# A vision tower's Mamba stage: two of three convolution tiles on VectorE straight from PSUM, the x product in another bank, and the second direction's copies one unit later

## The chip, the cores and the metric

The kernel runs on all eight cores of one Trainium2 chip. Each core takes eight of the 64 images; the cores do not exchange data. The time is that of the slowest core, in microseconds. In what follows PE is TensorE, DVE is VectorE, ACT is ScalarE, POOL is GpSimd and SP is the engine that issues DMAs.

## The reference, cut to what matters

Five layers run one after the other: a tokenizer with a deformable convolution, a bidirectional Mamba layer, an attention layer with an MLP, a second attention, and a mixture of experts. The change lies in the Mamba layer alone:

```python
def _mamba(h, in_w, conv_w, conv_b, xproj_w, dt_w, dt_b, A_log, Dp, out_w):
    xz = h @ in_w.T
    u, z = jnp.split(xz, 2, axis=-1)
    up = jnp.pad(u, ((0, 0), (D_CONV - 1, 0), (0, 0)))
    uc = conv_b + sum((conv_w[:, k] * up[:, k:k + Ls, :] for k in range(D_CONV)))
    u = jax.nn.silu(uc)
    dbl = u @ xproj_w.T
    dt, Bm, Cm = dbl[..., :DT_RANK], dbl[..., DT_RANK:DT_RANK + D_STATE], dbl[..., DT_RANK + D_STATE:]
    delta = jax.nn.softplus(dt @ dt_w.T + dt_b)
    A = -jnp.exp(A_log)
    def step(hst, ins):
        d_t, B_t, C_t, u_t = ins
        dA = jnp.exp(d_t[..., None] * A)
        hst = dA * hst + (d_t * u_t)[..., None] * B_t[:, None, :]
        y = jnp.einsum('bds,bs->bd', hst, C_t)
        return (hst, y)
    ...
    y = ys.transpose(1, 0, 2) + u * Dp
    return (y * jax.nn.silu(z)) @ out_w.T
fwd = _mamba(h, *params)
bwd = jnp.flip(_mamba(jnp.flip(h, 1), *params), 1)
```

## The kernel before, in words

A core holds 288 tokens (8 images of 36 positions, TOK). The 384 inner channels are three tiles k = 0, 1, 2 of 128 partitions, so a whole activation is 128 x 864. All is fp32. Each engine's program is one Python function that issues its instructions in order; semaphores join them, and nothing reorders them, so the order of the work is the order of the code.

**Head of the layer.** PE multiplies the input (in-product, L1086) for tile 0 into a bank of mb_hs, for tiles 1 and 2 into the two banks of mb_free (in_banks). DVE copies tiles 0 and 2 to SBUF as u_pre (L1326), ACT copies tile 1 (L1192). The causal convolution of four taps is done by PE for tiles 0 and 1 (`conv`, L1005: four matmuls with diagonal weights, each in two passes, so eight records a tile) and by DVE for tile 2 (`own_conv`, L1317 and L1320: four instructions, reading u_pre). ACT applies SiLU in the order 0, 2, 1 (`silu`, L1130). PE forms the x product in that order (`xproj`, L1014) into bank halves[3] of mb_hs. DVE copies its first twelve rows (`dt_rows`, L1266), ACT, after loading the table for exp and log, the 32 rows B and C (`rows`, L1143). PE then runs the three dt matmuls (L1027) with three one-row broadcasts between them (`first_row`, L1041: B of units 0 and 1, C of unit 0), and after them the 12 column pieces of the gate product (`gates`, L1047). Meanwhile ACT and DVE compute delta and du.

**Units.** A unit n is one state of one direction: 16 forward (0 to 15), 16 backward. ACT writes the decays exp(delta A) of a unit into one of two PSUM tiles mb_hs (`decays`, L1186), POOL writes bu = du B (L1256), DVE runs the scan (L1299) and multiplies by C (`times_c`, L1307; for every third unit POOL does it, L1242), and PE adds the product into mb_ps_y with identity weights (`total`, L1067). Unit 1, 4, 7 ... are POOL's; the others (`own`) are DVE's. DVE has two buffers mb_prod: its third product (unit 3) waits until PE has added the first (unit 0). Call that product c3 and that addition total(0).

**Second direction's convolution.** PE runs it inside the first units: `other_conv(k)` (L1005 again, into mb_free) after the gates have been copied out by ACT (`copy_gates`, L1134, after the decays of unit 0). ACT copies each result out (`copy_conv(k)`, L1138), after the decays of units 1, 2 and 3. On PE the three other_conv stand ahead of total(0), and on ACT a copy stands ahead of the next unit's decays.

Of the kernel before, what the change touches and what calls it, by code (L numbers as in the profile page):

```python
# [31 lines left out]
KS = 4  # L32
# [48 lines left out]
DT = D_INNER // P  # L81
# [9 lines left out]


POOL_LAG = 3
SILU_ORDER = (0, 2, 1)

# [773 lines left out]
def mamba(nc, weights, R, ident, bcD, later_weights, diags):  # L871
# [7 lines left out]
    with ExitStack() as ctx:  # L879
# [20 lines left out]
        ps_y = m.ps("ps_y", [P, 2 * BANK])  # L900
# [25 lines left out]
        def by_image(t):  # L926
            return t.rearrange("p (i q) -> p i q", q=POS)
# [3 lines left out]
        conv_banks = halves[0:3]  # L931
        free_banks = [free[:, b * BANK:(b + 1) * BANK] for b in range(2)]
        in_banks = [halves[3], *free_banks]
        x_banks = [halves[3], free_banks[1]]
        out_banks = [*free_banks, halves[0]]
        DIR1 = 1 + DT

# [59 lines left out]
        def _(pe):  # L997
            def conv(d, k, bank):
                o, x = by_image(bank[:, 0:TOK]), by_image(u_pre[:, k, :])
                for j in range(KS):  # L1000
                    if d == 0:
                        to, of = o[:, :, j:POS], x[:, :, 0:POS - j]
                    else:
                        to, of = o[:, :, 0:POS - j], x[:, :, j:POS]
                    last = pe.matmul(to, diag[:, k, KS - 1 - j, :], of, start=j == 0, stop=j == KS - 1)  # L1005
                return last
# [28 lines left out]
            def first_row(n):  # L1035

                _, bank, row = first_rows[n]
                pe.wait_ge(x_copied, 1)
                pe.wait_ge(dt_copied, 1)
                pick = ident[B_ROW:XP, B_ROW + row:B_ROW + row + 1].to_broadcast([XP - B_ROW, P])  # L1040
                pe.matmul(bank, pick, dbl[0][B_ROW:XP, :], start=True, stop=True).then_inc(row_mm, 1)  # L1041

            def gates():
                for k in range(DT):
                    for a, b in pieces(k):
                        for h in range(2):
                            last = pe.matmul(free[:, a:b], W_in["w"][:, h, (DT + k) * P:(DT + k + 1) * P],  # L1047
                                             featT[:, h, a - k * TOK:b - k * TOK], start=h == 0, stop=h == 1)
                last.then_inc(item_mm, 1)
# [37 lines left out]
                                     start=h == 0, stop=h == 1)  # L1087
                last.then_inc(u_mm, 1)
            pe.wait_ge(diags.ready, 1)
            for k in range(DT - 1):  # L1090
                pe.wait_ge(u_copied[k], 1)
                conv(0, k, conv_banks[k]).then_inc(conv_mm, 1)
            pe.wait_ge(*W.ready)
            xproj(0)
            dt_(0)
# [26 lines left out]
        @run_on(nc.scalar)  # L1122
        def _(act):
            def silu(k):
                if k == DT - 1:
                    act.wait_ge(tap_done, KS)
                else:
                    act.wait_ge(conv_mm, k + 1)
                src = u[0][:, k, :] if k == DT - 1 else conv_banks[k][:, 0:TOK]
                act.activation(u[0][:, k, :], src, ACT.Silu, bias=conv_b[:, k:k + 1]).then_inc(silu_done, 1)  # L1130

            def copy_gates():
# [3 lines left out]
            def copy_conv(k):  # L1136
                act.wait_ge(item_mm, 2 + k)
                act.activation(u[1][:, k, :], free_banks[k % 2][:, 0:TOK], ACT.Identity, bias=conv_b[:, k:k + 1]  # L1138
                               ).then_inc(item_copied, 1)
# [69 lines left out]
            for n in range(UNITS):  # L1209
                if n == 1:  # L1210
                    act.wait_ge(row_copied, 3)
                decays(n)
                if n == 0:
                    copy_gates()
                if 1 <= n <= DT:
                    copy_conv(n - 1)
                if n == 6:

                    act.wait_ge(item_copied, 1 + DT)
                    act.activation(u[1][:], u[1][:], ACT.Silu).then_inc(silu_done, 1)  # L1220
# [41 lines left out]
        def _(dve):  # L1262
# [46 lines left out]

            def own_conv(k):  # L1310

                o, x = by_image(u[0][:, k, :]), by_image(u_pre[:, k, :])
                dve.wait_ge(u_copied[k], 1)
                for j in range(KS):
                    to, of, tap = o[:, :, j:POS], x[:, :, 0:POS - j], W["taps"][:, k, KS - 1 - j:KS - j]
                    if j == 0:
                        dve.tensor_scalar(to, of, tap, None, ALU.mult).then_inc(tap_done, 1)  # L1317
                    else:
                        dve.wait_ge(tap_done, j)
                        dve.scalar_tensor_tensor(out=to, in0=of, scalar=tap, in1=to, op0=ALU.mult, op1=ALU.add  # L1320
                                                 ).then_inc(tap_done, 1)

            dve.wait_ge(*W.ready)
            for k in (0, 2):
                dve.wait_ge(u_mm, k + 1)
                dve.tensor_copy(u_pre[:, k, :], in_banks[k][:, 0:TOK]).then_inc(u_copied[k], 1)  # L1326
            own_conv(DT - 1)
            dt_rows(0)
            dve.wait_ge(a_exp, 1)
            dve.tensor_scalar(a_neg[:], a_log[:], -1.0, None, ALU.mult).then_inc(a_done, 1)  # L1330
# [1119 lines left out]
```

## Time and profile before

| what | us |
|---|---|
| median of 3 runs (333.69 to 337.07) | 334.94 |
| the profiled execution, its own time | 333.79 |
| its span on the slowest core (core 2) | 332.4 |
| spans of the eight cores | 329.1 to 332.4 |
| between span and time of the profiled execution | 1.4 |
| Mamba layer on core 2, from the in-product to the last scans | 91 to 196 |

The times in the rows are of core 2 from its first instruction, unless a group names another core. The granted clock is 1.00 at 2.4 GHz and 0.50 at 1.2 GHz.

### The profile page before, as it was taken

The numbers are of one execution on the slowest core, as the hardware profiler recorded it, in microseconds if no ns is written. First come the engines' busy times: TensorE is split into PE (matmuls) and PEld (weight loads), VectorE is DVE, ScalarE is ACT, GpSimd is POOL, SyncE is SP. The second block draws the span as 40 slices with busy tenths as digits, with TensorE's granted clock in tenths as the row PEclk, the third lists the DMA queues.
The fourth block names the chain that finished last, engine by engine and source line by source line (L and its number), as shares of the span: only waits on it lengthen the run. The fifth ranks groups of instructions, "written<-read, shape, count | busy, mean of one in ns | idle before, by whom it ended". The sixth has DMA issues, their size and how long they took to land. (4 is left out here: it accounts for less than half of the span.)

```text
span 332.4 us, 4992 instructions; the slowest of 8 cores (329.1 to 332.4 us)
## 1 busy us (share of the span) xinstructions
PE 281.9 (85%) x1824; PEld 202.2 (61%) x1824; DVE 232.2 (70%) x398; ACT 159.2 (48%) x320; POOL 108.1 (33%) x81
## 2 busy tenths in 40 slices
PE   8998869799698997877755686998898988999997
PEld 7456659598666753443322245777786667777665
DVE  0759999691537699999999975193805776269651
ACT  1859975800168578654444532634261345343120
POOL 1000000000024999959999902530300640000000
PEclk9959979999797699995999999999999999799999
DMA  6835980000004997497996000010000010000000
GB/s 139 202 89 122 215 196 29 26 27 6 2 0 55 200 248 207 87 185 188 179 237 163 0 0 0 2 21 10 1 2 0 0 23 9 0 1 2 0 0 27
DMA packets 19367, 24.11 MB, mean 73 GB/s; under 512 B 6567, under 2 KB 16062, under 8 KB 19216
## 3 DMA queue, kind: packets, MB, share of 16 engines
q1 hardware_dynamic: 19344, 23.81, 31.2%
q8 instruction: 14, 0.23, 0.3%
q14 instruction: 9, 0.07, 0.1%
HBM read 23.00 MB, written 0.33 MB: 70 GB/s over the span
## 5 line engine op out<-in xcount | busy, mean ns | idle before, releaser
L1256 POOL TENSOR_TENSOR mb_bu<-mb_du,mb_b_row 128x864 f32<-128x864 f32 x31 | 61.6, 2021 | 3.9 <-DVE mb_du L1282 3.9
L1067 PE MATMUL mb_ps_y<-mb_prod,ident 128*128 128x512 f32 (+1 forms) x88 | 39.9, 583 | 21.0 <-DVE mb_prod L1307 20.9
L1299 DVE TENSOR_TENSOR_SCAN mb_hs<-mb_hs,mb_bu 128x864 f32<-128x864 f32 x22 | 42.9, 1949 | 3.5 <-ACT mb_hs L1186 3.5
L1067 PEld LDWEIGHTS mb_ps_y<-mb_prod,ident 128*128 128x128 f32 x88 | 16.2, 201 | 43.1 <-DVE mb_prod L1307 30.9
L431 PE MATMUL tok_ring<-tok_wts,tok_stem_pt 120*32 120x432 f32 (+1 forms) x240 | 35.6, 561 | 2.3 <-DVE tok_wts L667 2.3
L432 PE MATMUL tok_ring<-tok_wts,tok_stem_pt 120*32 120x144 f32 (+1 forms) x240 | 33.5, 298 | 0.0
L1186 ACT ACTIVATE mb_hs<-mb_free,mb_a_neg 128x288 f32<-128x288 f32 x48 | 20.1, 472 | 24.0 <-DVE mb_prod L1307 20.9
L798 POOL TENSOR_TENSOR R<-R,mb_x 96x576 f32<-96x576 f32 x1 | 1.4, 1397 | 90.3 <-ACT mb_x L778 90.3
L432 PEld LDWEIGHTS tok_ring<-tok_wts,tok_stem_pt 120*32 120x32 f32 (+1 forms) x240 | 27.3, 115 | 3.0
L667 DVE TENSOR_TENSOR tok_wts<-tok_wts,tok_coords_b 120x2880 f32<-120x2880 f32 (+3 forms) x12 | 25.9, 2158 | 0.4
L1186 ACT ACTIVATE mb_hs<-mb_delta,mb_a_neg 128x288 f32<-128x288 f32 x48 | 21.7, 493 | 8.0 <-DVE mb_prod L1307 6.0
L2097 PE MATMUL exp_ps<-ahead_eln_feat,w_exp_w 96*128 96x288 f32 x96 | 24.7, 411 | 0.2 <-DVE exp_hh L2248 0.2
L542 ACT ACTIVATE tok_wts<-tok_coords_b,tok_pix_xy 120x576 f32<-120x576 f32 x35 | 24.8, 770 | 0.0
L1307 DVE TENSOR_TENSOR mb_prod<-mb_hs,mb_c_row 128x864 f32<-128x864 f32 x22 | 23.3, 1057 | 0.8
L2097 PEld LDWEIGHTS exp_ps<-ahead_eln_feat,w_exp_w 96*128 96x128 f32 x96 | 17.8, 190 | 6.4 <-issue 1.2
L1242 POOL TENSOR_TENSOR mb_prod_p<-mb_kept,mb_c_row 128x864 f32<-128x864 f32 x10 | 20.2, 2021 | 0.3 <-DVE mb_kept L1299 0.2
L1299 DVE TENSOR_TENSOR_SCAN mb_kept<-mb_hs,mb_bu 128x864 f32<-128x864 f32 x10 | 19.5, 1947 | 0.4 <-POOL mb_bu L1256 0.4
L431 PEld LDWEIGHTS tok_ring<-tok_wts,tok_stem_pt 120*32 120x32 f32 (+1 forms) x240 | 15.5, 112 | 3.1 <-DVE tok_wts L667 3.1
L663 DVE TENSOR_SCALAR tok_wts<-tok_wts 120x2880 f32<-120x2880 f32 (+3 forms) x12 | 13.8, 1154 | 4.4 <-ACT tok_wts L542 4.4
L1067 PE MATMUL mb_ps_y<-mb_prod_p,ident 128*128 128x512 f32 (+1 forms) x40 | 16.3, 530 | 0.0
L2176 ACT ACTIVATE exp_h<-exp_ps,w_exp_b 128x288 f32<-128x288 f32 (+1 forms) x14 | 6.2, 496 | 16.9 <-PE exp_ps L2097 16.9
L468 PE MATMUL tok_ps_dcn<-tok_w_dcn,tok_sampled 128*96 128x192 f32 x72 | 12.3, 328 | 0.7 <-ACT tok_sampled L549 0.7
(410 smaller groups left out, 579.0 us busy)
## 6 DMA issues: line engine op xcount, KB each, us to landing
mb_c_row<-bc_scratch SPq DMA_DIRECT2D x31, 144.0 KB, 8.1
mb_b_row<-bc_scratch SPq DMA_DIRECT2D x30, 144.0 KB, 6.4
tok_coords_b<-offset_scratch SPq DMA_DIRECT2D x7, 540.0 KB, 8.6
w_exp_w<-in_e_w SPq DMA_DIRECT2D x6, 384.0 KB
tok_w_dcn<-in_dcn_w SPq DMA_DIRECT2D x1, 1152.0 KB, 9.6
w_mlp_w<-in_ffn_w SPq DMA_DIRECT2D x2, 576.0 KB
tok_patches<-in_patches SPq DMA_DIRECT2D x6, 168.0 KB, 4.7
w_inp_w<-in_in_w SPq DMA_DIRECT2D x1, 576.0 KB
```

The costliest lines, as they stand in the source:

```text
L431: pe.matmul(out[c * QUAD:(c + 1) * QUAD, 0:MAIN], lhs, w[0:rows, k, 0:MAIN], start=k == 0, stop=k == KT - 1)
L432: last = pe.matmul(out[CHUNKS * QUAD:P, c * REST:(c + 1) * REST], lhs, w[0:rows, k, MAIN:SMP], start=False, stop=k == KT - 1 and c == CHUN ...
L542: last = act.activation(y.rearrange("p (h s) -> p h s", h=2) if n == 0 else y, src, ACT.Abs, bias=pix_xy[:, 1 + k:2 + k])
L663: dve.tensor_scalar(y[:, a:b, :], y[:, a:b, :], 1.0, 1.0, ALU.min, ALU.subtract).then_inc(haty_done, 1)
L667: dve.tensor_tensor(w, w, coords_b[:, n, 1, :].unsqueeze(1).to_broadcast([PT, b - a, SMP]), ALU.mult).then_inc(wts_done, 1)
L1067: last = pe.matmul(ps_y[:, at_cols], ident[:], flat(x)[:, at_cols], start=n == 0, stop=n == UNITS - 1)
L1186: last = act.activation(hs[n % HS_RING][:, k * TOK:(k + 1) * TOK], (delta, delta1)[d][:, k, :], ACT.Exp, scale=a_neg[:, k, s:s + 1])
L1242: pool.tensor_tensor(prod_p[i % 2][:], kept[i % 2][:], c_row[n % ROW_RING][:].unsqueeze(1).to_broadcast([P, DT, TOK]), ALU.mult).then_inc( ...
L1256: pool.tensor_tensor(bu[n % RING][:], du[d][:], b_row[n % ROW_RING][:].unsqueeze(1).to_broadcast([P, DT, TOK]), ALU.mult).then_inc(bu_done, 1)
L1299: dve.tensor_tensor_scan(o, a, x, 0.0, ALU.mult, ALU.add).then_inc(scan_done, 1)
L1307: dve.tensor_tensor(prod[i % 2][:], hs[n % HS_RING][:, 0:YCOLS].rearrange("p (k t) -> p k t", t=TOK), c_row[n % ROW_RING][:].unsqueeze(1). ...
L2097: last = pe.matmul(bank[g][0:rows(q), 0:TOK], lhs, featT[:, h, :], start=h == 0, stop=h == 1)
```

## The change: what it does

DVE now convolves tiles 0 and 2 (OWN_CONV) and reads the in-product from PSUM; the copies of these tiles to u_pre follow after both convolutions and serve only the second direction. PE keeps the convolution of tile 1 alone. SiLU and the x product go in the order 0, 1, 2. The x product moves to a bank of mb_ps_y, as halves[3] is read longer. PE waits for the late copies ahead of first_row(2) and ahead of the gates. ACT's three copies of the second direction come one unit later, after the decays of units 2, 3 and 4.

```diff
-SILU_ORDER = (0, 2, 1)
+SILU_ORDER = (0, 1, 2)
+OWN_CONV = (0, 2)
...
-        x_banks = [halves[3], free_banks[1]]
+        x_banks = [ps_y[:, 0:BANK], free_banks[1]]
...
+                if n == 2:
+                    pe.wait_ge(u_copied[0], 1)
...
             def gates():
+                for k in (1, 2):
+                    pe.wait_ge(u_copied[k], 1)
...
-            for k in range(DT - 1):
-                pe.wait_ge(u_copied[k], 1)
-                conv(0, k, conv_banks[k]).then_inc(conv_mm, 1)
+            pe.wait_ge(u_copied[1], 1)
+            conv(0, 1, conv_banks[1]).then_inc(conv_mm, 1)
...
-                if 1 <= n <= DT:
-                    copy_conv(n - 1)
+                if 2 <= n < 2 + DT:
+                    copy_conv(n - 2)
...
-                o, x = by_image(u[0][:, k, :]), by_image(u_pre[:, k, :])
-                dve.wait_ge(u_copied[k], 1)
+                o, x = by_image(u[0][:, k, :]), by_image(in_banks[k][:, 0:TOK])
+                at = KS * OWN_CONV.index(k)
+                dve.wait_ge(u_mm, k + 1)
...
-            for k in (0, 2):
-                dve.wait_ge(u_mm, k + 1)
+            for k in OWN_CONV:
+                own_conv(k)
+            for k in OWN_CONV:
                 dve.tensor_copy(u_pre[:, k, :], in_banks[k][:, 0:TOK]).then_inc(u_copied[k], 1)
-            own_conv(DT - 1)
```

On DVE, from the end of the layer norm to the copy of the dt rows, there stood (mb_u is the convolution's result, w_scn_taps its weights, mb_hs and mb_free the PSUM banks of the in-product):

```order
L758 TENSOR_SCALAR mb_feat<-mln_ps_t,w_mln_gb 96x288
L1326 COPY mb_u_pre<-mb_hs 128x288
L1326 COPY mb_u_pre<-mb_free 128x288
L1317 TENSOR_SCALAR mb_u<-mb_u_pre,w_scn_taps 128x288
L1320 SCALAR_TENSOR_TENSOR mb_u<-mb_u_pre,w_scn_taps,mb_u 128x8x35
L1320 SCALAR_TENSOR_TENSOR mb_u<-mb_u_pre,w_scn_taps,mb_u 128x8x34
L1320 SCALAR_TENSOR_TENSOR mb_u<-mb_u_pre,w_scn_taps,mb_u 128x8x33
L1266 COPY mb_dbl<-mb_hs 12x288
```

And now, on the same engine at the same place:

```order
L759 TENSOR_SCALAR mb_feat<-mln_ps_t,w_mln_gb 96x288
L1322 TENSOR_SCALAR mb_u<-mb_hs,w_scn_taps 128x288
L1325 SCALAR_TENSOR_TENSOR mb_u<-mb_hs,w_scn_taps,mb_u 128x8x35
L1325 SCALAR_TENSOR_TENSOR mb_u<-mb_hs,w_scn_taps,mb_u 128x8x34
L1325 SCALAR_TENSOR_TENSOR mb_u<-mb_hs,w_scn_taps,mb_u 128x8x33
L1322 TENSOR_SCALAR mb_u<-mb_free,w_scn_taps 128x288
L1325 SCALAR_TENSOR_TENSOR mb_u<-mb_free,w_scn_taps,mb_u 128x8x35
L1325 SCALAR_TENSOR_TENSOR mb_u<-mb_free,w_scn_taps,mb_u 128x8x34
L1325 SCALAR_TENSOR_TENSOR mb_u<-mb_free,w_scn_taps,mb_u 128x8x33
L1332 COPY mb_u_pre<-mb_hs 128x288
L1332 COPY mb_u_pre<-mb_free 128x288
L1270 COPY mb_dbl<-mb_ps_y 12x288
```

Four instructions of a convolution are added, all eight read PSUM, and both copies have moved behind them.

On ACT, in the first units, there stood the copy of the gates, the decays of a unit (three instructions) and the copies of the second direction's convolution in turn:

```order
L1134 ACTIVATE mb_z_gate<-mb_free 128x864
L1186 ACTIVATE mb_hs<-mb_delta,mb_a_neg 128x288 x3
L1138 ACTIVATE mb_u<-mb_free,w_scn_cols 128x288
L1186 ACTIVATE mb_hs<-mb_delta,mb_a_neg 128x288 x3
L1138 ACTIVATE mb_u<-mb_free,w_scn_cols 128x288
L1186 ACTIVATE mb_hs<-mb_delta,mb_a_neg 128x288 x3
L1138 ACTIVATE mb_u<-mb_free,w_scn_cols 128x288
```

And now:

```order
L1138 ACTIVATE mb_z_gate<-mb_free 128x864
L1190 ACTIVATE mb_hs<-mb_delta,mb_a_neg 128x288 x6
L1142 ACTIVATE mb_u<-mb_free,w_scn_cols 128x288
L1190 ACTIVATE mb_hs<-mb_delta,mb_a_neg 128x288 x3
L1142 ACTIVATE mb_u<-mb_free,w_scn_cols 128x288
L1190 ACTIVATE mb_hs<-mb_delta,mb_a_neg 128x288 x3
L1142 ACTIVATE mb_u<-mb_free,w_scn_cols 128x288
```

The decays of units 1 and 2 now follow each other, and every copy stands behind one unit more.

On PE, from the in-product to the x product (four taps of a tile are the rows 128x288 to 128x8x33), there stood:

```order
L1086 MATMUL mb_free<-mb_feat,w_inp_w 128x288 x4
L1005 MATMUL mb_hs<-mb_u_pre,diag_taps 128x288
L1005 MATMUL mb_hs<-mb_u_pre,diag_taps 128x8x35
L1005 MATMUL mb_hs<-mb_u_pre,diag_taps 128x8x34
L1005 MATMUL mb_hs<-mb_u_pre,diag_taps 128x8x33
L1005 MATMUL mb_hs<-mb_u_pre,diag_taps 128x288
L1005 MATMUL mb_hs<-mb_u_pre,diag_taps 128x8x35
L1005 MATMUL mb_hs<-mb_u_pre,diag_taps 128x8x34
L1005 MATMUL mb_hs<-mb_u_pre,diag_taps 128x8x33
L1014 MATMUL mb_hs<-mb_u,w_scn_w_x 64x288 x3
```

And now:

```order
L1091 MATMUL mb_free<-mb_feat,w_inp_w 128x288 x4
L1006 MATMUL mb_hs<-mb_u_pre,diag_taps 128x288
L1006 MATMUL mb_hs<-mb_u_pre,diag_taps 128x8x35
L1006 MATMUL mb_hs<-mb_u_pre,diag_taps 128x8x34
L1006 MATMUL mb_hs<-mb_u_pre,diag_taps 128x8x33
L1015 MATMUL mb_ps_y<-mb_u,w_scn_w_x 64x288 x3
```

One tile's convolution is gone from PE, and the x product is written to mb_ps_y.

## Rows read from the trace of the kernel before

**Rows 1.** Spans of two cores and their mean granted clock.

```profile
core 2: 332.4 us, clock 0.948
core 3: 332.1 us, clock 0.959
```

**Rows 2.** Timeline of core 2, the head of the layer: start, duration, instruction, idle before it.

```profile
92.56 0.46 DVE L1326 COPY mb_u_pre<-mb_hs 128x288 f32<-128x288 f32 x1 [1.42 <-PE mb_hs L1086]
...
94.22 3.89 PE L1005 MATMUL mb_hs<-mb_u_pre,diag_taps 128*128 128x288 f32 x16
...
94.91 0.37 DVE L1317 TENSOR_SCALAR mb_u<-mb_u_pre,w_scn_taps 128x288 f32<-128x288 f32 x1
95.32 1.58 DVE L1320 SCALAR_TENSOR_TENSOR mb_u<-mb_u_pre,w_scn_taps,mb_u 128x280 f32<-128x280 f32 x3
96.29 0.50 ACT L1130 ACTIVATE mb_u<-mb_hs,w_scn_cols 128x288 f32<-128x288 f32 x1 [1.06 <-PE mb_hs L1005]
96.93 0.54 ACT L1130 ACTIVATE mb_u<-mb_u,w_scn_cols 128x288 f32<-128x288 f32 x1
...
98.04 1.67 PE L1014 MATMUL mb_hs<-mb_u,w_scn_w_x 128*64 128x288 f32 x6
98.15 0.50 ACT L1130 ACTIVATE mb_u<-mb_hs,w_scn_cols 128x288 f32<-128x288 f32 x1 [0.68 <-PE mb_hs L1005]
...
99.96 0.40 ACT L1143 ACTIVATE mb_dbl<-mb_hs 32x288 f32<-32x288 f32 x1
```

**Rows 3.** Timeline of core 2, first broadcast matmul, gates, and an operation that reads PSUM.

```profile
100.41 0.50 PE L1041 MATMUL mb_ps_y<-mb_dbl,ident 32*128 32x288 f32 x1
...
102.06 5.46 PE L1047 MATMUL mb_free<-mb_feat,w_inp_w 96*128 96x288 f32 x16
...
103.54 0.46 DVE L1270 SCALAR_TENSOR_TENSOR mb_delta<-mb_hs,mb_delta 128x288 f32<-128x288 f32 x1
```

**Rows 4.** Core 2 by microsecond: PE, PEld, DVE, ACT, POOL busy, then the granted clock.

```profile
99.00:100.00 1.00, 0.71 (x3) 0.14 (x1) 0.26 (x1) 0.99 (x2) 0.00 (x0) 1.00 0.00 0
...
103.00:104.00 1.00, 1.00 (x5) 0.87 (x4) 0.95 (x3) 0.97 (x4) 0.33 (x1) 0.60 0.88 18
...
113.00:114.00 1.00, 1.00 (x5) 0.77 (x4) 0.00 (x0) 1.00 (x4) 1.00 (x1) 0.78 1.05 307
```

**Rows 5.** Timeline of core 2, the first units up to the gates' copy and conv(1,0).

```profile
107.56 0.89 ACT L1134 ACTIVATE mb_z_gate<-mb_free 128x864 f32<-128x864 f32 x1 [0.71 <-PE mb_free L1047]
108.35 1.34 ACT L1186 ACTIVATE mb_hs<-mb_delta,mb_a_neg 128x288 f32<-128x288 f32 x3
...
108.51 4.04 PE L1005 MATMUL mb_free<-mb_u_pre,diag_taps 128*128 128x288 f32 x8 [0.98 <-ACT mb_z_gate L1134]
...
109.92 1.95 DVE L1299 TENSOR_TENSOR_SCAN mb_kept<-mb_hs,mb_bu 128x864 f32<-128x864 f32 x1
```

**Rows 6.** Timeline of core 2, units 2 and 3: copy, scan, total(0) on PE, c3.

```profile
112.59 0.50 ACT L1138 ACTIVATE mb_u<-mb_free,w_scn_cols 128x288 f32<-128x288 f32 x1 [2.90 <-PE mb_free L1005]
...
114.36 1.97 DVE L1299 TENSOR_TENSOR_SCAN mb_hs<-mb_hs,mb_bu 128x864 f32<-128x864 f32 x1 [2.50 <-ACT mb_hs L1186]
...
116.62 1.61 PE L1067 MATMUL mb_ps_y<-mb_prod,ident 128*128 128x512 f32 x4
...
119.32 1.06 DVE L1307 TENSOR_TENSOR mb_prod<-mb_hs,mb_c_row 128x864 f32<-128x864 f32 x1
```

**Rows 7.** Timeline of core 3: its gates and its second direction on PE.

```profile
100.43 3.41 PE L1047 MATMUL mb_free<-mb_feat,w_inp_w 96*128 96x288 f32 x16
...
106.08 8.79 PE L1005 MATMUL mb_free<-mb_u_pre,diag_taps 128*128 128x288 f32 x24 [2.24 <-ACT mb_z_gate L1134]
```

**Rows 8.** The clock of core 3, columns as in Rows 4.

```profile
105.00:106.00 1.00, 0.00 (x0) 0.00 (x0) 0.69 (x1) 1.00 (x3) 1.00 (x2) 0.61 0.67 218
...
112.00:113.00 1.00, 1.00 (x6) 0.85 (x5) 1.00 (x1) 0.00 (x0) 1.00 (x1) 0.98 1.05 236
```

**Rows 9.** Core 2 in the middle of the layer, columns as in Rows 4.

```profile
130.00:140.00 10.00, 9.65 (x30) 4.65 (x29) 9.93 (x8) 6.25 (x14) 9.73 (x6) 1.00 0.40 92
```

More of the change, by code:

```diff
@@ L1124, in silu @@
             def silu(k):
-                if k == DT - 1:
-                    act.wait_ge(tap_done, KS)
-                else:
-                    act.wait_ge(conv_mm, k + 1)
-                src = u[0][:, k, :] if k == DT - 1 else conv_banks[k][:, 0:TOK]
+                if k in OWN_CONV:
+                    act.wait_ge(tap_done, KS * (OWN_CONV.index(k) + 1))
+                else:
+                    act.wait_ge(conv_mm, 1)
+                src = u[0][:, k, :] if k in OWN_CONV else conv_banks[k][:, 0:TOK]
                 act.activation(u[0][:, k, :], src, ACT.Silu, bias=conv_b[:, k:k + 1]).then_inc(silu_done, 1)
@@ L1318, in own_conv @@
                     else:
-                        dve.wait_ge(tap_done, j)
+                        dve.wait_ge(tap_done, at + j)
                         dve.scalar_tensor_tensor(out=to, in0=of, scalar=tap, in1=to, op0=ALU.mult, op1=ALU.add
```

## The prediction

> **What bounds the kernel now.** I read the list of cores first: core 2 sets the time with a span of 332.4, core 3 is 0.3 behind it [rows 1]. The change lies in the Mamba layer, so I went to its timeline and not to the chain of the whole program. In the head of the layer PE is the engine that the others wait for. It runs two convolutions in 3.89 (94.22 to 98.11) and then the x product in 1.67, to 99.71 [rows 2]; DVE's own convolution (95.32 + 1.58 = 96.90) and its SiLU (96.93) are done long before. Beside PE there is ACT: its third SiLU starts at 98.15, 0.04 after PE's second convolution, and its copy of B and C follows at 99.96, that is 1.31 after that SiLU has ended, behind a table load [rows 2]. The first broadcast matmul on PE starts at 100.41, 0.05 after this copy [rows 3]. So the head ends on ACT, with PE's x product close by.
>
> In the first units DVE has one long wait: the scan of unit 2 (114.36) came after 2.50 idle, for the decays on ACT [rows 6]. ACT in turn had stood 2.90 for PE with the copy at 112.59 ahead of those decays [rows 6]. PE was late for two reasons: the second direction's convolution can start only when the gates are copied out (107.56 + 0.89, start 108.51 [rows 5]), and it runs at half clock. Eight records took 3.89 / 2 = 1.95 in the head and take 4.04 here [rows 2, 5]. The granted clock of core 2 is 1.00 at 99, falls to 0.50 at about 103.2 (0.60 over that microsecond) and is back at about 113.44 (0.78) [rows 4]. Before the fall PE had idled from 99.71 to the dt matmuls, then run matmuls of 13 and 32 rows and the first of the gates [rows 2, 3, 4]. After this place DVE is busy 9.93 of 10, POOL 9.73 [rows 9]: a microsecond won on DVE here moves the rest of the layer and, as the later layers wait for it, the end.
>
> **The change, the head.** PE loses one convolution, 1.95: tile 1 runs from 94.22 to 96.17. DVE starts at 92.56, where the copy of tile 0 stood. The first instruction of a convolution from PSUM is not in the trace: 0.37 from SBUF, and a copy from the same bank takes 0.46 [rows 2]. I take 0.46, as it is the same bank and shape, and 0.04 to the next. The other three take 1.58 from SBUF [rows 2]; one of this kind that reads PSUM takes 0.46 instead of 0.53 [rows 3]. I take 0.53, since its pattern is the same. So 2.08 for a tile: 94.64 and 96.72. Bounds: 0.37 + 0.04 + 3 x 0.48 = 1.85 a tile, end 96.26; and with 0.09 (0.46 less 0.37) added to each from-SBUF duration, about 2.4 a tile, end 97.4.
>
> A copy from PSUM (0.46) beside the same kind of instruction from SBUF (0.37) shows a price for PSUM, and the pair 0.46 and 0.53 shows none [rows 2, 3]. The Trainium skill, VectorE: DVE Perf Modes, section "Rules for kernel authors", advises to copy PSUM to SBUF first where many operations follow, and the section on the TRN2 errata of the same page gives 120 cycles fixed for a PSUM source against 58 for SBUF at 0.96 GHz. That is an estimate of 0.065 per instruction; on the six instructions that I priced as from SBUF it makes 0.39, and by it the forecast below would be about 334.8.
>
> SiLU 0 is ready early. SiLU 1 follows PE by 0.12 as now (96.17, so 96.29 to 96.79), SiLU 2 starts at 96.83, and its input is ready at 96.72; it takes 0.54 (source in SBUF, [rows 2]) and ends at 97.37 instead of 98.65. The table load and the copy follow, so B and C are there 1.28 earlier and the first broadcast starts at 99.13. If DVE ends at 97.4, the gain is 0.7. The x product ends at 97.37 + 0.03 + 1.67 / 3 = 97.96. DVE's two late copies (2 x 0.49, to 97.70) lie ahead of the dt copy, under SiLU 2 and this product; without that cover they would cost up to 0.98. PE's new waits for these copies are met at 97.70, well before the gates and the third broadcast. The other bank costs nothing: the broadcast that overwrites it waits for both of its readers already. The stores of B and C by SP start 1.28 earlier.
>
> **The change, the units.** ACT runs the decays of units 1 and 2 without the copy between. Unit 2 can then start right after unit 1's scan, 109.92 + 1.95 = 111.9, so the wait of 2.50 is gone. If nothing else held it, this and the head would give 2.50 + 1.28 = 3.8. What is late next is PE. The copies of unit 0's product wait for nothing new, but c3 on DVE needs total(0), which stands on PE behind all three convolutions: it runs from 116.62 to 118.23, and c3 starts at 119.32 [rows 6]. There are 1.1 of slack; as DVE gains more than PE, c3 becomes PE's.
>
> **PE's clock decides.** Work on PE, in microseconds at full clock: from the first broadcast (100.41) to the end of the gates (102.06 + 5.46 = 107.52 [rows 3]) 2.79 before the fall and 4.32 / 2 after it, 4.95. From the start of the second direction (108.51 [rows 5]) to the end of total(0) (118.23) 4.93 / 2 before the rise and 4.79 after, 7.26. Between them 0.99 for the copy of the gates. The trace of before does not show where the clock will fall once PE has one convolution less. Between 96.2 and 99.1 PE keeps only the x product, in pieces that wait for SiLU, a gap, and the dt matmuls. Before, that thinner stretch began at 99.7. So I put the fall early, at 99.8; its late bound is core 3, where PE ran all gates at full clock in 3.41 and the clock fell at 105.2, after they had ended [rows 7, 8]. The rise I put at 113.8: it came 4.9 after the start of the second direction on core 2, and 6.0 after it on core 3 [rows 5, 4, 7, 8], which gives 114.3 and more, while 113.44 is the time of now.
>
> Then: 0.67 of the 4.95 at full clock, 4.28 x 2 = 8.56, gates end at 108.36 (now 107.52). The second direction starts at 109.35. Till 113.8 it does 2.23 of 7.26; the other 5.03 end at 118.83. c3 starts at about 118.9 instead of 119.32: **0.4 gained**. DVE alone would have been there earlier: decays of unit 1 end at 108.40 + 0.79 + 1.34 = 110.53, its scan at 112.5, and c3 comes 4.96 after the scan of unit 2 (114.36 to 119.32), at 117.5. The moved copy lies behind conv(1,0), 109.35 + 4.04 = 113.4; with its 0.50 and the decays' 1.34 unit 3 is ready at 115.3, and DVE needs it at 115.5. So the copies cost nothing, by a hair; were they later, c3 would still be PE's.
>
> Core 3, which has its fall late now, gains nothing by an early fall and is 0.3 behind: one more reason not to go past 0.4. The profiled execution took 333.79 with a span of 332.4, 1.15 below the median; 0.4 less is 333.4 for it, and **334.5** for the median of 334.94.
>
> **Rivals.** *The clock falls after the gates, as on core 3.* Gates end at 99.13 + 1.65 + 3.41 = 104.19; ACT is then still at the decays of unit 0, so the second direction starts 2.24 later, as there [rows 7], at 106.43. On core 3 its three convolutions took 8.79 and total(0) some 1.4 more, so c3 starts near 116.7; with a shorter low stretch it is DVE's, at 115.5. Gain 2.6 to 3.8, take 3.0: 331.9. For it speaks that core 3 came through the same narrow matmuls at full clock; against it, that core 2 did not, and that the change takes PE work out just ahead.
>
> *The fall moves with the work*, to 103.2 - 1.28 = 101.9. All of PE comes 1.28 earlier, total(0) ends at 116.95 if the rise moves too, at 117.6 if not. Gain 1.7 to 2.3, take 2.0: 332.9.
>
> *Slower: the rise comes late as well.* The stretch at half clock grows at its end by as much as at its head (3.4, to 116.9), because the second direction starts 0.84 later than now. Each later microsecond costs 0.5: from a rise after 114.7 on, c3 is later than now. At 116.9 total(0) ends at 109.35 + 7.55 + 3.48 = 120.4, 1.1 lost: 336.1. Against it: full-size matmuls then run without a gap from 109.35, as they did before the rise at 113.44.
>
> *The change doesn't do what it says*: DVE's convolutions from PSUM last so long that SiLU 2 waits for them. Above 97.6 as their end the head gains under 0.5, and with the early fall the time is 335.0. For it: no row of this very form.
>
> **How the numbers follow.** The early fall 0.52; the fall after the gates 0.18; the fall that moves with the work 0.17; the late rise 0.10; long convolutions 0.03. The three runs of before spread by 3.4, so I add about 0.9 on either side: from 331.9 - 0.9 to 336.1 + 0.3, **331.0 to 336.4**. Over 1% (3.35, about what a measurement can tell from no change) faster needs 331.6: half of the late fall (0.09), a fifth of the moved fall (0.03) and a tenth of the early one (0.05) by the spread of the runs, 0.17. Slower by over 1% needs 338.3, which only a rise far later than in the rival gives, or the spread: 0.06. Within 1%: 0.77.
>
> **What would show it.** In the profile after: eight DVE instructions from PSUM, ending near 96.7; B and C copied at about 98.7; no wait of 2.5 before the scan of unit 2; the granted clock down at about 99.8, gates of over 6 us; and DVE waiting about 1.4 for PE ahead of c3. I am wrong if the gates take 3.4 at full clock (then the gain is near 3), or if the time changes outside this layer, where shifted work can meet the clock otherwise.

## The result: about 3.1 us faster, with the gates at full clock

| what | us |
|---|---|
| after, median of 20 runs (330.29 to 341.73) | 333.0 |
| before, 20 runs beside them | 336.06 |
| ratio after / before, 95% interval | 0.9908 [0.9879, 0.9936] |
| profiled execution of after, its span on core 2 | 333.09, 331.8 |

The ratio is worth 3.1 us (0.0092 x 336.06). I had forecast 0.4, and the step on which that hung failed: the clock did not fall early. What came is the first rival, whose gain I had taken as 3.0. That 333.0 lies inside 331.0 to 336.4 was luck: the range was drawn around the rivals, this one included, and the forecast itself rested on the step that failed.

In some executions the cores of one die, or of both, run at a lower granted clock and take some per cent longer; ratios and means over executions leave these out, and of e5's profile only the other six cores are read, since cores 0 and 1 show a mean clock of 0.891 and 0.892.

Below, "+" is time from the first in-product matmul of the Mamba layer on the same core (91.23 before, 93.75 after, both on core 2), since the cores begin the layer at different times.

**The head.** DVE on core 2 of after; columns as in [rows 2], whose DVE and ACT lines these answer.

```profile
95.07 0.52 DVE L1322 TENSOR_SCALAR mb_u<-mb_hs,w_scn_taps 128x288 f32<-128x288 f32 x1 [1.43 <-PE mb_hs L1091]
95.62 1.57 DVE L1325 SCALAR_TENSOR_TENSOR mb_u<-mb_hs,w_scn_taps,mb_u 128x280 f32<-128x280 f32 x3
97.11 0.51 DVE L1322 TENSOR_SCALAR mb_u<-mb_free,w_scn_taps 128x288 f32<-128x288 f32 x1
97.66 1.57 DVE L1325 SCALAR_TENSOR_TENSOR mb_u<-mb_free,w_scn_taps,mb_u 128x280 f32<-128x280 f32 x3
```

The form that was in no row of before costs 0.52 for the first tap and 1.57 for the other three: 2.04 from one tile to the next (95.07 to 97.11), where I had put 2.08. ACT on the same core:

```profile
98.80 0.50 ACT L1134 ACTIVATE mb_u<-mb_hs,w_scn_cols 128x288 f32<-128x288 f32 x1 [0.51 <-PE mb_hs L1006]
99.26 0.54 ACT L1134 ACTIVATE mb_u<-mb_u,w_scn_cols 128x288 f32<-128x288 f32 x1
99.82 1.28 ACT L1199 ACT_TABLE_LOAD   x1
101.11 0.40 ACT L1147 ACTIVATE mb_dbl<-mb_ps_y 32x288 f32<-32x288 f32 x1
```

The chain is the one of before, SiLU, table load, copy of B and C, only sooner. PE on core 2, to set beside [rows 3, 5, 6]:

```profile
101.57 0.50 PE L1044 MATMUL mb_ps_y<-mb_dbl,ident 32*128 32x288 f32 x1
...
103.21 3.41 PE L1052 MATMUL mb_free<-mb_feat,w_inp_w 96*128 96x288 f32 x16
108.82 7.48 PE L1006 MATMUL mb_free<-mb_u_pre,diag_taps 128*128 128x288 f32 x24 [2.19 <-ACT mb_z_gate L1138]
116.13 1.61 PE L1072 MATMUL mb_ps_y<-mb_prod,ident 128*128 128x512 f32 x4
```

The first broadcast comes at +7.82 instead of +9.18, 1.36 earlier. The gates take 3.41 instead of 5.46 [rows 3], as on core 3 of before [rows 7]; in after this is so on all eight cores. PE then waits 2.19 for ACT, also as on that core. The granted clock says why (windows of core 2: PE busy and count, granted clock, DMA share, GB/s; compare [rows 4]):

```profile
107.00:108.00 1.00, 0.00 (x0) 1.00 1.01 122
108.00:109.00 1.00, 0.18 (x1) 0.86 0.69 222
109.00:110.00 1.00, 1.00 (x3) 0.50 0.40 145
...
112.00:113.00 1.00, 1.00 (x5) 0.93 0.86 227
```

It falls near 108.7, when PE has stood idle for two microseconds after the gates, and is back at 112.1: 3.4 at half clock (1.2 GHz), where seven cores of before had 10.2 (+11.7 to +22) and core 3 had 6.8. And DVE in the units, beside [rows 6]:

```profile
112.89 1.94 DVE L1303 TENSOR_TENSOR_SCAN mb_hs<-mb_hs,mb_bu 128x864 f32<-128x864 f32 x1
114.86 1.06 DVE L1311 TENSOR_TENSOR mb_prod<-mb_hs,mb_c_row 128x864 f32<-128x864 f32 x1
115.84 1.95 DVE L1303 TENSOR_TENSOR_SCAN mb_hs<-mb_hs,mb_bu 128x864 f32<-128x864 f32 x1
117.88 1.06 DVE L1311 TENSOR_TENSOR mb_prod<-mb_hs,mb_c_row 128x864 f32<-128x864 f32 x1
```

Unit 2's scan no longer waits (2.50 before), and c3 (117.88) follows unit 3's scan by 0.1, with PE's total(0) ended at 117.75: of the wait for PE at most 0.15 is left on any core. c3 stands at +24.1, against +28.1: 4.0 won in the layer, and 3.8 to 4.2 on seven cores (core 3: 3.1). At the layer's end (mb_y, below) 2.9 to 4.1 of it are left, the least on core 4.

**Where about one microsecond of it went.** The spans of all cores in after [rows 1]:

```profile
core 0: 325.3 us, clock 0.974
core 1: 326.3 us, clock 0.974
core 2: 331.8 us, clock 0.957
core 3: 325.8 us, clock 0.974
core 4: 331.5 us, clock 0.949
core 5: 326.8 us, clock 0.974
core 6: 329.0 us, clock 0.962
core 7: 324.3 us, clock 0.974
```

The mean span is 327.6, 3.5 under that of before (331.1), but the slowest core sets the time, and two cores stand out. From the first multiplication by the gates (mb_y, at the end of the layer) to the last instruction, five cores take 133.5 to 133.7, core 6 135.05, core 2 135.5 and core 4 136.7. Core 2 also began the layer late, at 93.75 where the other seven began at 88.2 to 91.0, and core 4 lost 1.2 inside the layer, behind a wait of DVE for the DMA of a C row:

```profile
121.64 1.06 DVE L1311 TENSOR_TENSOR mb_prod<-mb_hs,mb_c_row 128x864 f32<-128x864 f32 x1 [1.75 <-DMA mb_c_row<-bc_scratch]
```

In the stretch from mb_y to the end core 4 and core 5 do the same work; two windows of core 4, 29 and 31 us after its mb_y:

```profile
224.00:226.00 2.00, 1.66 (x35) 0.92 0.01 1
226.00:228.00 2.00, 2.00 (x8) 0.50 0.04 8
```

and on core 5, whose mb_y came 1.6 earlier:

```profile
224.00:226.00 2.00, 2.00 (x23) 1.00 0.00 0
226.00:228.00 2.00, 2.00 (x14) 1.00 0.00 0
```

On core 4 the clock falls and stays low for 10 us, on core 5 it does not. Ahead of this PE waits 1.88 us on core 4, and 1.96 on core 5, for the DMA of the second pair of values of the first attention (core 4):

```profile
224.34 0.26 PE L1504 MATMUL fat_ps_c<-val_spread,fat_probT 108*64 108x51 f32 x1 [1.88 <-DMA val_spread<-val_plain]
```

So a falling clock is an issue twice: inside the layer, and in the later layers, where it makes some cores longer than others. It does so in before too: there five of the eight cores have a fall in this stretch, here three, and the stretch takes 134.7 in the mean of the cores, here 134.4. This pair of profiles therefore does not show later layers that got longer. Over the executions the mean span of the cores is 328.1 in after and 330.6 to 331.0 in the runs of before beside the experiments, 2.5 to 2.8 apart, where the cores have won 3.6 on average at mb_y.

### The profile page after: what moved, and what is told of

It reads as the page before. It is cut to its first block and busy times, and to the rows that moved or that the text cites. A ratio compares the mean times of both kernels' runs of the same rounds, so it can differ in the third digit from the quotient of the medians.

```text
span 331.8 us, 4981 instructions; the slowest of 8 cores (324.3 to 331.8 us)
## 1 busy us (share of the span) xinstructions
PE 277.4 (84%) x1816; PEld 198.0 (60%) x1816; DVE 234.3 (71%) x402; ACT 159.5 (48%) x320; POOL 108.1 (33%) x81
## 3 DMA queue, kind: packets, MB, share of 16 engines
q1 hardware_dynamic: 19344, 23.81, 30.6%
## 5 line engine op out<-in xcount | busy, mean ns | idle before, releaser
L1072 PE MATMUL mb_ps_y<-mb_prod,ident 128*128 128x512 f32 (+1 forms) x88 | 38.4, 564 | 21.6 <-DVE mb_prod L1311 21.5
L432 PE MATMUL tok_ring<-tok_wts,tok_stem_pt 120*32 120x432 f32 (+1 forms) x240 | 38.7, 603 | 2.7 <-DVE tok_wts L668 2.7
L433 PE MATMUL tok_ring<-tok_wts,tok_stem_pt 120*32 120x144 f32 (+1 forms) x240 | 36.6, 315 | 0.0
L433 PEld LDWEIGHTS tok_ring<-tok_wts,tok_stem_pt 120*32 120x32 f32 (+1 forms) x240 | 28.7, 121 | 4.0
L2102 PE MATMUL exp_ps<-ahead_eln_feat,w_exp_w 96*128 96x288 f32 x96 | 24.7, 411 | 0.2 <-DVE exp_hh L2253 0.2
L543 ACT ACTIVATE tok_wts<-tok_coords_b,tok_pix_xy 120x576 f32<-120x576 f32 x35 | 24.7, 768 | 0.0
L1246 POOL TENSOR_TENSOR mb_prod_p<-mb_kept,mb_c_row 128x864 f32<-128x864 f32 x10 | 20.3, 2030 | 0.0
L432 PEld LDWEIGHTS tok_ring<-tok_wts,tok_stem_pt 120*32 120x32 f32 (+1 forms) x240 | 16.4, 116 | 3.5 <-DVE tok_wts L668 3.5
L550 ACT ACTIVATE tok_sampled<-tok_ring 128x432 f32<-128x432 f32 x8 | 4.2, 522 | 20.9 <-PE tok_ring L433 20.9
```

Of the source, the lines that this page charges most:

```text
L432: pe.matmul(out[c * QUAD:(c + 1) * QUAD, 0:MAIN], lhs, w[0:rows, k, 0:MAIN], start=k == 0, stop=k == KT - 1)
L433: last = pe.matmul(out[CHUNKS * QUAD:P, c * REST:(c + 1) * REST], lhs, w[0:rows, k, MAIN:SMP], start=False, stop=k == KT - 1 and c == CHUN ...
L543: last = act.activation(y.rearrange("p (h s) -> p h s", h=2) if n == 0 else y, src, ACT.Abs, bias=pix_xy[:, 1 + k:2 + k])
L1072: last = pe.matmul(ps_y[:, at_cols], ident[:], flat(x)[:, at_cols], start=n == 0, stop=n == UNITS - 1)
L1246: pool.tensor_tensor(prod_p[i % 2][:], kept[i % 2][:], c_row[n % ROW_RING][:].unsqueeze(1).to_broadcast([P, DT, TOK]), ALU.mult).then_inc( ...
L2102: last = pe.matmul(bank[g][0:rows(q), 0:TOK], lhs, featT[:, h, :], start=h == 0, stop=h == 1)
```

## The experiments

The table has the milestones of each run's profile as "+", then the stretch from mb_y to the end on the cores, and the time with its ratio to the runs of before beside it. Values are of most cores; the others stand in brackets.

| run | first broadcast | gates take | unit 2 scan | c3 | unit 4 scan | mb_y to end | time, ratio |
|---|---|---|---|---|---|---|---|
| before | 9.18 | 5.4-5.7 (3.41) | 23.1-23.4 (22.3) | 28.1-28.4 (27.3) | 29.0-29.3 (28.3) | 133.7-136.8 | |
| after | 7.82 | 3.41 | 19.15 | 24.1-24.3 | 25.1-25.3 | 133.5-136.7 | 333.0, 0.991 |
| e1_head_only | 7.82 | 3.41 | 20.4-20.7 | 25.4-25.7 | 26.4-26.6 | 136.7-136.9 | 337.1, 1.001 |
| e2_copies_only | 9.18 | 5.5-5.8 or 3.41 | 20.5-20.7 | 26.9-27.1 (25.5) | 27.8-28.1 (26.5) | 133.1-137.1 | 334.8, 0.998 |
| e3_copies_total | 9.18 | 5.4-5.8 (3.41) | 20.5-20.7 | 25.5-25.6 | 26.5-26.6 | 133.1-136.4 | 333.8, 0.996 |
| e4_from_sbuf | 9.2-9.5 (8.95) | 5.4-6.1 (3.41) | 20.6-21.3 (20.3) | 27.2-27.5 (25.2) | 28.1-28.5 (26.2) | 133.5-138.3 | 336.3, 1.002 |
| e5_hold_head | 9.18 | 3.41 | 20.6 (22.4) | 25.55 (27.4) | 26.5 (28.3) | 135.3-136.8 | 334.6, 0.997 |
| e6_three_tiles | 9.85-10.0 | 6.55 | 23.65-23.8 | 30.2-30.6 | 31.2-31.6 | 133.1-138.1 | 338.4, 1.010 |
| e7_later_fill | 7.82 | 3.41 | 19.15 | 24.2 (24.4) | 25.2 (25.4) | 134.4-135.1 | 330.4, 0.987 |
| e8_gap_fill | 7.82 | 3.41 | 19.15 | 24.1 (24.7) | 25.1 (25.7) | 133.6-137.1 | 331.9, 0.993 |
| e9_before_fill | 9.18 | 5.4-5.7 | 23.1-23.4 | 28.1-28.4 | 29.0-29.4 | 133.4-138.5 | 336.0, 0.999 |
| e10_after_fill | 7.82 | 3.41 | 19.15 | 24.2 | 25.2 | 133.5-138.3 | 332.9, 0.993 |
| e11_head_fill | 7.82 | 3.41 | 20.4-20.7 | 25.4-25.7 | 26.3-26.6 | 133.7-135.5 | 331.3, 0.988 |
| e12_before_fill12 | 9.18 | 5.5-5.9 | 23.1-23.5 | 28.1-28.5 | 29.1-29.5 | 134.5-135.1 | 335.0, 0.999 |

The ratios' 95% intervals are about 0.003 to 0.005 to either side.

### The parts of the change

**e1_head_only**: the change with the copies where they stood.

```diff
-                if 2 <= n < 2 + DT:
-                    copy_conv(n - 2)
+                if 1 <= n <= DT:
+                    copy_conv(n - 1)
```

> The new head (two convolutions on VectorE, other bank), with the second direction's copies where they were before. Theory A, TensorE's clock: the gates run at full clock, 3.4 instead of 5.5, so the second direction starts about 2 earlier and the wait of 2.50 ahead of unit 2's scan shrinks to about 1.1 although the copy still stands there; 2.6 faster than before. Rival B, the parts add up and the clock has no share: the head gives its 1.3 and the wait of 2.5 stays; 1.3 faster.

The head alone holds the clock through the gates. It does so on all 48 cores of the six profiles with this head (after, e1, e7, e8, e10, e11), while with the head of before (before, e2, e3, e9, e12) the clock fell in the gates on 33 cores of 40. The wait ahead of unit 2's scan is then 1.46 (DVE of core 4), not 2.50:

```profile
111.80 1.97 DVE L1303 TENSOR_TENSOR_SCAN mb_hs<-mb_hs,mb_bu 128x864 f32<-128x864 f32 x1 [1.46 <-ACT mb_hs L1190]
```

The layer wins some 2.5, to which the moved copies of the full change add some 1.3 (c3 at 25.5 and at 24.2). The whole time wins nothing: all eight cores took 136.7 to 136.9 after the layer, with a fall of the clock some 30 us behind it. See e11.

**e2_copies_only**: the kernel before with the copies one unit later, the reverse of the diff above.

> The kernel before with the second direction's copies one unit later, nothing else. Theory A: the wait ahead of unit 2's scan goes, but the clock falls as before within the gates, total(0) ends at about 118.2 and VectorE waits about 1.4 ahead of c3; 1.0 faster than before. Rival B: the whole 2.5 is won.

The 2.5 are gone from unit 2, and 1.6 of them come back at once at c3 (core 4):

```profile
117.38 1.06 DVE L1307 TENSOR_TENSOR mb_prod<-mb_hs,mb_c_row 128x864 f32<-128x864 f32 x1 [1.59 <-PE mb_ps_y L1067]
```

The layer wins 1.0 to 1.2 there (29.0-29.3 to 28.1). That the clock falls as before was right for four cores only: on the other four the gates ran at full clock. Three of these fell at +15.6 and have c3 at +26.9; on core 1 the clock did not fall in this part, and c3 was at +25.5. The time, 0.998 [0.9941, 1.0013], is not clear of no change.

**e3_copies_total**: e2, and on PE total(0) ahead of the third convolution.

```diff
             for k in range(DT):
+                if k == DT - 1:
+                    total(0)
                 other_conv(k)
...
-                if n in own:
+                if n in own and n > 0:
                     total(n)
```

> As the run with the copies alone, and on TensorE total(0) stands ahead of the last of the three convolutions of the second direction. Theory A, c3 waits for total(0): that wait goes and 2.4 are won against the kernel before, 1.4 more than by the copies alone. Rival B: nothing waits there, so this equals the run with the copies alone.

PE on core 4, in the new order:

```profile
108.20 6.28 PE L1005 MATMUL mb_free<-mb_u_pre,diag_taps 128*128 128x288 f32 x16 [0.98 <-ACT mb_z_gate L1136]
114.31 1.61 PE L1067 MATMUL mb_ps_y<-mb_prod,ident 128*128 128x512 f32 x4
115.76 2.03 PE L1005 MATMUL mb_free<-mb_u_pre,diag_taps 128*128 128x288 f32 x8
```

c3 comes at +25.5 without a wait although the clock still falls in the gates of this core, which take 5.61: some 2.6 won in the layer. So c3's second bound was total(0) behind three convolutions, as the prediction had it, and two ways lead past it: order or clock.

**e4_from_sbuf**: the change, but DVE first copies tiles 0 and 2 to SBUF and convolves from there.

```diff
-                o, x = by_image(u[0][:, k, :]), by_image(in_banks[k][:, 0:TOK])
+                o, x = by_image(u[0][:, k, :]), by_image(u_pre[:, k, :])
...
             for k in OWN_CONV:
+                dve.wait_ge(u_mm, k + 1)
+                dve.tensor_copy(u_pre[:, k, :], in_banks[k][:, 0:TOK]).then_inc(u_copied[k], 1)
                 own_conv(k)
...
```

> The changed kernel, but VectorE copies tiles 0 and 2 to SBUF first and convolves them from there. Theory A: the two copies (0.46 each) stand ahead of the convolutions, the second ends 0.8 later than in the changed kernel, B and C come 0.7 later, and 2.4 are won against the kernel before instead of 3.1. Rival: instructions that read SBUF are that much shorter that nothing is lost, 3.1.

It lost 1.1 to 1.7 in the head. On core 5 it was 1.67, about half of it in one instruction and the rest in the two copies. DVE on core 5:

```profile
92.60 0.46 DVE L1331 COPY mb_u_pre<-mb_hs 128x288 f32<-128x288 f32 x1 [1.42 <-PE mb_hs L1091]
93.09 1.34 DVE L1322 TENSOR_SCALAR mb_u<-mb_u_pre,w_scn_taps 128x288 f32<-128x288 f32 x1
...
96.45 0.37 DVE L1322 TENSOR_SCALAR mb_u<-mb_u_pre,w_scn_taps 128x288 f32<-128x288 f32 x1
```

and POOL beside it:

```profile
92.33 1.40 POOL L799 TENSOR_TENSOR R<-R,mb_x 96x576 f32<-96x576 f32 x1 [90.36 <-ACT mb_x L779]
93.67 0.60 POOL L1237 MEMSET mb_dbl<- 32x288 f32 x2
```

The first tap from SBUF takes 1.34 beside POOL's addition and memsets, and 0.37 when POOL is done; in the changed kernel the same tap from PSUM runs beside the same addition in 0.52. The Trainium skill, SBUF — State Buffer, section "Who interferes with whom", says that a two-port DVE operation and GpSimd take the same pair of SBUF ports by turns, whole instructions at a time; the pair of numbers agrees. The advice of the Trainium skill, VectorE: DVE Perf Modes, section "Rules for kernel authors", to copy PSUM to SBUF first where many operations follow, which the prediction weighed, loses here (1.002 against 0.991). The late head let the clock fall in the gates again on seven cores. On core 0, where the tap took 0.80, it did not, and c3 came at +25.2; on core 6, whose first broadcast was only 0.26 later (+9.21 against +8.95), it did, and c3 came at +27.2.

### The clock inside the layer

**e5_hold_head**: the kernel before with one matmul more, in the gap between x product and dt matmuls; nothing reads its result.

```diff
                 last.then_inc(x_mm, 1)
+                if d == 0:
+                    pe.matmul(free[:, 0:TOK], diag[:, 0, 0, :], u_pre[:, 1, :], start=True, stop=True)
```

> The kernel before with one matmul more on PE (128 rows, 128x288) between the x product and the dt matmuls, where PE idles 0.54; its result is not read. Theory that the clock's fall inside the gates is what makes the second direction late: the gates run at full clock in 3.41 as on core 3 of before, the second direction starts about 0.8 earlier from the in-product (16.5 instead of 17.3), the scan of unit 2 comes 0.8 to 1.3 earlier, and so does unit 4 (28.3 to 27.8 instead of 29.1). Rival, that what PE does in this gap has no part in the fall: gates 5.5, nothing moves. In both the DVE side of the head (first broadcast at +9.18) stays.

PE on core 4:

```profile
100.57 0.75 PE L1017 MATMUL mb_free<-mb_u_pre,diag_taps 128*128 128x288 f32 x2
...
102.99 3.41 PE L1049 MATMUL mb_free<-mb_feat,w_inp_w 96*128 96x288 f32 x16
```

One filled gap, with the gates at the place that they have in before, and they run at full clock (2.4 GHz) on all six cores read. On five of these the clock does not fall in this part at all, the 2.5 wait is gone and 2.6 are won in the layer, more than the theory's 0.8 to 1.3; on core 3 it falls at +15.6 and c3 stands at +27.4, as on core 3 of before (+27.3), whose gates ran at full clock already. So on those five cores the wait of 2.5 that the moved copies remove had been there because PE ran at half clock. In time it gave only some 1.1, not clear of no change (0.9966 [0.9927, 1.0005]): the later layers took 135.3 to 136.8 on these six cores.

**e6_three_tiles**: DVE convolves the third tile too; PE has no convolution in the head.

```diff
-OWN_CONV = (0, 2)
+OWN_CONV = (0, 1, 2)
...
-            pe.wait_ge(u_copied[1], 1)
-            conv(0, 1, conv_banks[1]).then_inc(conv_mm, 1)
...
```

> The changed kernel with the third tile convolved by DVE too, so that PE has no convolution in the head and next to nothing from 3.1 after the in-product's start to the x product. Theory of the prediction (PE's thin stretch ahead of the gates brings the fall early): the granted clock is down before the gates end, gates 5 or more, second direction near +19, c3 near +29, which is nearly 5 later than in the changed kernel: time near 338. Rival (the clock holds through the gates whatever comes ahead of them): gates 3.41, everything 2.1 later by the third convolution on DVE (first broadcast +9.9, c3 +26.3): time near 335.

Here the forecast's mechanism does appear. PE and granted clock on core 5 (in-product at 89.59), in windows of 2:

```profile
93.60:95.60 2.00, 0.67 (x2) 1.00 0.00 0
95.60:97.60 2.00, 0.70 (x2) 1.00 0.00 0
97.60:99.60 2.00, 1.33 (x4) 0.64 0.00 0
99.60:101.60 2.00, 2.00 (x10) 0.50 0.06 18
```

```profile
102.62 6.55 PE L1052 MATMUL mb_free<-mb_feat,w_inp_w 96*128 96x288 f32 x16
```

PE stands idle for two thirds of the time from 93.6 to 97.6, the clock is down at +8.6, the gates take 6.55 and c3 stands at +30.5, 6 later than in the changed kernel. The changed kernel, with its one convolution on PE, kept the clock; this one, with none and with gates that begin 3.6 later (+13.0 against +9.5), did not.

**e8_gap_fill**: the change with four matmuls in the 2.19 after the gates.

```diff
             gates()
+            pe.wait_ge(row_copied, 2)
+            for _ in range(4):
+                pe.matmul(ps_y[:, 0:TOK], diag[:, 0, 0, :], u_pre[:, 1, :], start=True, stop=True)
```

> The changed kernel with four matmuls (128 rows, 128x288) in the 2.19 between gates and second direction; their result is not read. Theory: the clock then does not fall in this stretch, the second direction takes about 6 instead of 7.5 and the first total ends near +22.5 instead of +24.06, but c3 stays at +24.1 to +24.2, as DVE sets it now: gain in the layer 0 to 0.15. Rival, that c3 still waits for PE: unit 4 more than 0.5 earlier than +25.2.

The clock holds, total(0) ends at +22.8 instead of +24.06, and c3 moves by 0.1 on seven cores (on core 1 it is later): after the change DVE sets it to within that, and the 3.4 left at half clock cost no more. The time, 331.9, lies inside the spread of the plain change.

### The clock in the later layers

**e7_later_fill**: the change with PE's idle time filled in the later layers.

```diff
+                if p == 2 and tag == "fat":
+                    warm_up(pe, s0, ident, 12)
                 pe.wait_ge(v_in[p // 2], 16 * 2 * H3)
...
-                warm_up(pe, v1, ident, 2)
+                warm_up(pe, v1, ident, 7)
                 next_norm.turn(pe, 0, turns[0])
-                warm_up(pe, v1, ident, 2)
+                warm_up(pe, v1, ident, 6)
```

> The changed kernel with idle time of PE filled in the later layers: 12 matmuls of 128x128 in the 1.9 us in which the first attention waits for the DMA of the second pair of values, and 5 and 4 more ahead of two transposes of the last norm; their results are not read. Theory that the later layers cost 133.5 where the granted clock holds and 135 to 137 where it falls some 31 or 86 us after the layer: no such fall on any core, 133.5 to 133.9 from the layer's end to the end on all eight, slowest core near 330 and a median about 2 below the changed kernel, near 331. Rival, that these parts are longer for another reason (a late start, DMA): the falls go or not, 135 to 137 stays on two or three cores, median 333.

No core has a fall some 31 or 86 us after the layer, that part takes 134.4 to 135.1, and the spans are 326.0 to 328.4. With 330.4 (0.9874 [0.9831, 0.9917]; the change alone 0.9908) it has the lowest ratio here, though the intervals overlap. That part is 1 above my 133.5: each of the 12 matmuls has two records, so they take 2.87 and reach past the wait on four cores; on the other four the DMA came later, and 0.2 to 0.6 of the wait was left.

**e9_before_fill, e10_after_fill, e11_head_fill**: 7 instead of 12 there, 4 and 4 instead of 7 and 6, in the kernel before, in the change and in e1.

> The kernel before with idle time of PE filled in the later layers: 7 matmuls of 128x128 in the wait for the second pair of values in the first attention, and 2 more ahead of each of two transposes of the last norm; nothing reads them. Theory that the later layers cost 133.5 to 134.2 where the granted clock does not fall in them: that on all eight cores, most of which are there already in before (133.7 to 135.1, core 3 136.8), so a gain of 0.5 to 1.5, time near 334.5. Rival, that filling costs what it saves: 335.5, no change.

> The changed kernel with the same matmuls as the kernel before has in its filled form. Theory: layer as in the changed kernel (unit 4 at +25.2), later layers 133.5 to 134.2 on all cores, time near 329.5; against the filled kernel before the change is then worth the 3.9 to 4.1 that it wins in the layer (3.1 against a core like core 3 of before), more than the 3.1 of the plain pair. Rival, that the part of the layer's gain is given back by start times and not by the clock: the filled pair stands 3 or less apart.

> The changed kernel with the second direction's copies where they stood before (head only), and the same matmuls in the later layers. Theory that the 2.5 to 2.6 which the head alone wins in the layer were lost to the clock in the later layers: without such a fall 133.5 to 134.2 there on all cores, time near 331.5, some 2.5 under the filled kernel before. Rival, that this layer end hands something else to the later layers: 136.7 stays, time near 334.5 or more.

e11 came out near the expectation: no fall, 133.7-135.5 (four cores above the 134.2 expected), and the 2.5 of the head alone show as 331.3 where e1 without the filling had 337.1. e9 (334.5 expected, 336.0 measured) and e10 (329.5 and 332.9) missed: on two and on four cores the clock fell all the same, some 32 us after the layer, and the filled pair stands 2.3 apart (0.9994 and 0.9925), within the 3 that e10's rival allowed. The idle time that was left may have a part in this. On PE of core 1 in e10 the awaited DMA was late and 7 matmuls left 1.36 idle:

```profile
220.18 1.75 PE L141 MATMUL fat_ps_s<-ident 128*128 128x128 f32 x14
223.28 0.26 PE L1506 MATMUL fat_ps_c<-val_spread,fat_probT 108*64 108x51 f32 x1 [1.36 <-DMA val_spread<-val_plain]
```

On core 1 of e7 the DMA was as late and 12 left 0.23:

```profile
220.29 2.87 PE L141 MATMUL fat_ps_s<-ident 128*128 128x128 f32 x24
223.39 0.26 PE L1506 MATMUL fat_ps_c<-val_spread,fat_probT 108*64 108x51 f32 x1 [0.23 <-DMA val_spread<-val_plain]
```

The clock of core 1 in the 2 us from 226 is 0.50 in e10 and 1.00 in e7; the stretch from mb_y is 137.9 and 134.8. But the idle time left does not decide it alone. In e9, e10 and e11 eight cores had less than 0.5 left there, and none fell; sixteen had 1.07 to 2.11, and six fell, none of them among the four of e11 (1.63 to 1.99). So that e11 had no fall was partly luck. The late DMA itself comes with the filling: without it this matmul starts 29.0 to 29.8 after mb_y, and on these sixteen cores 30.4 to 31.4. Why was not tried.

**e12_before_fill12**: the kernel before with e7's filling.

> The kernel before with the longer filling (12 matmuls in the wait for the second pair of values, 5 and 4 more ahead of two transposes of the last norm). Theory that the idle time which is left in that wait lets the clock fall, and that 12 matmuls leave at most some 0.3 of it: no fall some 31 us after the layer on any core, 134.4 to 135.1 from there to the end, so a slowest core near 332 and a time of 334 to 335; beside the changed kernel with the same filling (330.42) that leaves the 3.9 to 4.1 won in the layer. Rival, that the changed kernel's later layers were level for another reason, such as an earlier end of its layer: falls at 29 to 41 on two or more cores and 336 or more.

All cores 134.5 to 135.1, no fall some 31 us after the layer, as expected; at most 0.5 of the wait was left (0.6 in e7). With the later layers level in both, the pair e12 and e7 differs by 1.16 points of the ratio (0.999 and 0.9874), 3.9 us: what the layer wins. The two were timed on different chips, each against before, so this carries an interval of some 2 us; by the mean span of the cores over the executions (330.8 and 327.2) it is 3.6. The filling alone is worth nothing to the kernel before (0.999), where five of eight cores were at 133.7 to 134.7 already and it costs some 1.

## Why the prediction was right or wrong, step by step

- **The head** held. DVE's second convolution ended at +5.48 (forecast 96.72, +5.49), B and C and the first broadcast came 1.36 earlier (1.28). The price of a source in PSUM, which I took from rows of other forms, was 0.52 for the first tap (0.46) and 0.52 for each other (0.53). The 0.065 more for each instruction, which I had worked out from the Trainium skill, VectorE: DVE Perf Modes (section on the TRN2 errata), is not what the rows show: 0.15 for the first tap (0.52 against 0.37) and nothing for the others (1.57 against 1.58 [rows 2]).
- **The moved copies** held: no wait at unit 2, none of ACT's decays late, no wait at unit 3. But the wait of 2.5 was not theirs alone: with the clock held and the copies unmoved it went too (e5).
- **c3 is PE's next** held as a mechanism (e2 against e3), given a long stretch at half clock.
- **"So I put the fall early, at 99.8" failed**, and with it the term that followed, gates of 8.56 ending at 108.36 and total(0) at 118.83. Measured on core 2 and set to the times of before (2.52 less), gates end at 104.10 and total(0) at 115.23; c3, at 115.36, is DVE's to within 0.15, 3.96 earlier. I read the thinning of PE's work from +5.0 to the gates as enough to bring the fall; the runs show that this stretch, with one convolution ahead of it, keeps the clock (48 cores of 48), and that the one of e6, with none, does not (none of eight). I had the rival's numbers (2.6 to 3.8, from core 3) and gave them 0.18. The upper end of the range took 0.3 for the spread of the runs where the text says 0.9; nothing hung on it.
- **The late rise** did not occur; the rise came at 112.1 on core 2, 3.3 after the second direction began.
- **Outside the layer**, which I had named only as a way to be wrong, about one of the four microseconds was lost again in time, and on e1 all of its 2.5, there in the later layers (136.8 in the mean of the cores, 134.7 in before): I had gone from c3 straight to the end.

Open: why seven cores of before fall at +11.7 to +12.0 and core 3, with the same program, at +15.6, and why the filled gap of e5 leaves five cores without any fall and core 3 with one. It is not the core: with the same head, cores 1, 3, 6 and 7 of e2 and cores 0 and 5 of e3 kept the clock through the gates, and none of e9 and e12. The Trainium skill, TensorE: Matmul & The Clock Gate, section "What's actually happening", says that the gate's watch runs freely and is not started by the kernel, so that the place of a change varies with when the work falls. Core 4 against core 5 above and core 3 against its neighbours agree with that; no run here moved a core's start alone. Nor was it tried why core 2 of after began the layer late, or what made the awaited DMAs late.

## What to carry to other kernels

When a chain waits for PE, read the granted clock of that stretch before moving work: here one extra matmul in a gap won as much in the layer (2.6, e5) as moving a whole convolution to another engine (2.5, e1). Then look past the stage: a gain that arrives at later layers can be taken back by a fall of the clock there (e1), so compare each core's later part with and without a low stretch, and fill the wait to its longest, not its usual length (12 matmuls kept the clock on all 16 cores of e7 and e12, 7 on 18 of 24). Where an engine can read PSUM directly, compare it with the copy while the other engines run, not alone.

## What the runs showed of the hardware that was not expected

- The first tap from SBUF, 0.37 by itself, took 0.80 to 1.40 on the eight cores beside POOL's addition and memsets; from PSUM it took 0.52 beside the same.
- The same idle of 1.9 before the same work let the clock fall on core 4 and not on core 5; a fall there cost 1.4 to 3.3 of the part's 133.5.
- Matmuls that nothing reads won 2.6 in the layer (e5) and kept the later clock on every core in e7, e11 and e12. In time only e11 is clear of the same kernel without them (0.988 against 1.001 for e1); e8, e9, e10 and e12 show no gain.
